# Batch attention as one stage: keys and values kept in SBUF, query blocks from last to first

### What does this kernel compute?

```python
def _L1_attn_ref(x, Wq, Wk, Wv):
    q = jnp.einsum('bsh,dh->bsd', x, Wq)
    k = jnp.einsum('bsh,dh->bsd', x, Wk)
    v = jnp.einsum('bsh,dh->bsd', x, Wv)
    kT = k.reshape(b, d, s)                    # a reshape, not a transpose
    scores = jnp.matmul(q, kT) / jnp.sqrt(jnp.float32(d))
    attn = jax.nn.softmax(scores, axis=0)      # over the batches
    tril = jnp.tril(jnp.ones((s, s), dtype=bool))
    attn_masked = jnp.where(tril[None, :, :], attn, jnp.float32(1e-09))
    return jnp.matmul(attn_masked, v)
x = x + _L1_attn_ref(_layernorm(x, axis=-1), Wq, Wk, Wv)
```

### Which lines change?

The two blocks become one, `batch_attention`. Keys are copied from PSUM straight to `k_all` and values to `v_all`, and both stay in SBUF. The queries of block 3 also stay; those of blocks 0 to 2 go to DRAM and come back in four parts of 512 KB, each asked for once its bank of the last scores with the old queries is written. The weights are loaded whole, by three transfers beside the first x, and split by ScalarE and VectorE in the same block. The pairs run from query block 3 to 0. The value projections of the last 4 batches run between the first four pairs' scores. A diagonal pair's scores get a mask of 2**100 added by one more matmul per bank, and 1e-9 is added to the diagonal's factor `rt` (128x128) and no longer to the weights (two halves of 128x1024); the sum over the batches is five additions that halve, instead of one strided reduction. GpSimd adds the values of the blocks that became unseen onto those of block 3 in place, so one matmul with the tile of 1e-9 serves all unseen blocks.

```diff
-    scratch = {k: nc.dram_tensor(f"{name}_{k}", (P, B * DC * S), F32, kind="Internal").ap() for k in "qkv"}
-    project(nc, name + "p", src, scratch, w)
-    attend_batch(nc, name + "s", src, dst, scratch, w)
+        queries = nc.dram_tensor(f"{name}_q", (P, NB - 1, B, DC, P), F32, kind="Internal").ap()
+        k_all = m.sbuf("k_all", B, DC, S)
+        v_all = m.sbuf("v_all", B, NB, D)
+        p_s = m.psum("p_s", B, P)
+        p_o = m.psum("p_o", RING, GB, D)
+        raw = [k_all[:, B - 1 - n, :, 0:D] for n in range(3)]
+        p_tr, p_q = (p_s[:, 8 * k:8 * k + 8].rearrange("p (c x) s -> p c (x s)", c=DC) for k in range(2))
+        p_k = p_o[:, 0:2].rearrange("p r g d -> p r (g d)")
+        p_vs = [p_o[:, 2 * k:2 * k + 2].rearrange("p r g d -> p (r g) d") for k in (1, 0)]
+        blocks = [(qb, jb) for qb in reversed(range(NB)) for jb in range(qb + 1)]
...
+                load(0)
+                sp.dma_start(ident[:], w["ident"]).then_inc(s_id, 16)
+                for n, k in enumerate(("bq", "bk", "bv")):
+                    sp.dma_start(raw[n], w[k].rearrange("(c p) d -> p c d", p=P)).then_inc(s_w, 16)
+                load(1)
+                load(2)
...
+                for n in range(B):
+                    a_q.wait(sp, at_(n), "row")
+                    sp.dma_start(queries[:, :, n].rearrange("p g c s -> p g (c s)"),
+                                 qT[n % 2][:].rearrange("p g c s -> p g (c s)")).then_inc(s_qs[n % 2].sem, 16)
+                    if n + 5 < B:
+                        norm.d_h.wait(sp, at_(n + 2))
+                        load(n + 5)
...
+                def queries_for(qb):
+                    for k in range(4):
+                        t_s.wait(sp, at_(last_of[qb + 1]), str(k))
+                        sp.dma_start(q_blk[:, 4 * k:4 * k + 4], queries[:, qb, 4 * k:4 * k + 4]).then_inc(s_q[k].sem, 16)
+
+                def put(qb, some):
+                    for g in some:
+                        n = group_of[qb, g]
+                        d_y.wait(sp, at_(n))
+                        sp.dma_start(rows_of(dst, n), yt[n % 2][:]).then_inc(s_y[n % 2], 16)
+                        if n + 2 < NB * G:
+                            load_x(n + 2)
...
+                def scores(n):
+                    qb, jb = blocks[n]
+                    for k in range(4):
+                        if n:
+                            d_sub.wait(pe, at_(n - 1), str(k))
+                        if jb == 0 and qb < NB - 1:
+                            s_q[k].wait(pe, at_(NB - 2 - qb))
...
+                        if jb == qb:
...
+                            pe.matmul(p_s[:, 4 * k:4 * k + 4, :], one_r[:],
+                                      mask_r[:].unsqueeze(1).to_broadcast([P, 4, P]), start=True, stop=False)
+                        for b in range(4 * k, 4 * k + 4):
+                            for c in range(DC):
+                                last = pe.matmul(p_s[:, b, :], k_all[:, b, c, jb * P:(jb + 1) * P], q_blk[:, b, c, :],
+                                                 start=c == 0 and jb != qb,
+                                                 stop=c == DC - 1 and (jb != qb or b % 4 == 3))
+                        t_s.mark(last, str(k))
+
+                def outputs(qb, some):
+                    d_w.wait(pe, at_(last_of[qb]), "mul")
+                    g_w.wait(pe, at_(last_of[qb]))
...
+                    for g in some:
+                        n = group_of[qb, g]
+                        if n >= RING:
+                            d_y.wait(pe, at_(n - RING))
+                        if qb < NB - 2:
+                            g_v.wait(pe, at_((NB - 3 - qb) * G + g))
+                        for i in range(GB):
+                            b = g * GB + i
+                            steps = [(at[order[qb, jb] % AT][:, b, :], jb) for jb in range(qb + 1)]
+                            if qb < NB - 1:
+                                steps.append((unseen[:], NB - 1))
...
+                turn_h(0)
+                for n in range(B):
+                    query(n)
+                    if n + 1 < B:
+                        turn_h(n + 1)
+                    key(n)
+                    if n < B - LATE:
+                        value(n)
+                pe.wait_ge(s_z, 1)
+                for n in range(LATE):
+                    scores(n)
+                    value(B - LATE + n)
+                scores(4)
+                outputs(3, range(0, 4))
+                scores(5)
+                outputs(3, range(4, G))
+                scores(6)
+                scores(7)
+                outputs(2, range(0, 4))
+                scores(8)
+                outputs(2, range(4, G))
+                scores(9)
+                outputs(1, range(G))
+                outputs(0, range(G))
...
+                def gather(qb, some):
+                    for g in some:
+                        b = g * GB
+                        total = v_all[:, b:b + GB, NB - 1, :]
+                        t_o.wait(pool, at_(group_of[qb, g]))
...
+                        g_v.mark(pool.tensor_tensor(total, total, v_all[:, b:b + GB, qb, :], ALU.add))
...
-                    d_w.mark(dve.tensor_reduce(sm[:], x, AX.X, ALU.add), "sum")
+                    a_e.wait(dve, at_(n), "1")
+                    d_w.mark(dve.tensor_tensor(e[:], a[:, 0:4, :], a[:, 4:8, :], ALU.add), "1")
+                    for k in (2, 3):
+                        a_e.wait(dve, at_(n), str(k))
+                        d_w.wait(dve, at_(n), str(k - 1))
+                        d_w.mark(dve.tensor_tensor(e[:], e[:], a[:, 4 * k:4 * k + 4, :], ALU.add), str(k))
+                    d_w.wait(dve, at_(n), "3")
+                    d_w.mark(dve.tensor_tensor(e[:, 0:2], e[:, 0:2], e[:, 2:4], ALU.add), "4")
+                    d_w.wait(dve, at_(n), "4")
+                    d_w.mark(dve.tensor_tensor(e[:, 0], e[:, 0], e[:, 1], ALU.add), "sum")
...
+                        d_rt.mark(dve.tensor_tensor(rt[:], rc[:], tri[:], ALU.mult), "tri")
...
+                        d_rt.mark(dve.tensor_tensor(rt[:], rt[:], fill[:], ALU.add), "fill")
...
-                    if jb == qb:
-                        d_w.wait(dve, at_(n), "mul")
-                        d_diag.mark(dve.tensor_tensor(x, x, fill[:].unsqueeze(1).to_broadcast([P, HB, P]), ALU.add), "fill")
...
+                for n in range(5):
+                    weigh(n)
+                output(3, range(0, 4))
+                weigh(5)
+                output(3, range(4, G))
+                weigh(6)
+                weigh(7)
+                output(2, range(0, 4))
+                weigh(8)
+                output(2, range(4, G))
+                weigh(9)
+                output(1, range(G))
+                output(0, range(G))
```

More of the change, by code:

```diff
@@ L106, in matmul_split @@
     return pe.matmul(out, lh, rh, start=False, stop=stop)
[L109 to L156, removed]
 class Norm:
@@ L1606 @@
 NB = S // P
+MASK = 2.0 ** 100
 def batch_attention(nc, name, src, dst, w):
-    scratch = {k: nc.dram_tensor(f"{name}_{k}", (P, B * DC * S), F32, kind="Internal").ap() for k in "qkv"}
-    project(nc, name + "p", src, scratch, w)
-    attend_batch(nc, name + "s", src, dst, scratch, w)
-def project(nc, name, src, scratch, w):
     with ExitStack() as ctx:
         m = Memory(nc, ctx, name)
[L1620 to L1624, removed]
-        ident, half = m.sbuf("ident", P), m.sbuf("half", 1)
[L1626 to L1636, removed]
@@ new lines, in batch_attention @@
+        tri, fill, unseen = (m.sbuf(k, P) for k in ("tri", "fill", "unseen"))
+        xo = [m.sbuf(f"xo{k}", GB, D) for k in range(2)]
+        xt = []
+        norm = Norm(m, NB, lambda t: xt[t.step % 3], half)
+        with ExitStack() as early:
+            e = Memory(nc, early, name + "p")
+            hT_hi = [e.sbuf(f"hT{b}h", DC, S, dt=F32R) for b in range(B)]
+            xt.extend(e.sbuf(f"xt{k}", NB, D) for k in range(3))
+            h = e.sbuf("h", NB, D)
+            qT = [e.sbuf(f"qT{k}", NB - 1, DC, P) for k in range(2)]
+            wq, wk = ([e.sbuf(f"w{n}{k}", DC, D, dt=F32R) for k in "hl"] for n in "qk")
+            e.sbuf("gap", DC, D)
+            hT_lo = [e.sbuf(f"hT{k}l", DC, S, dt=F32R) for k in range(LATE)]
+            wv = [e.sbuf(f"wv{k}", DC, D, dt=F32R) for k in "hl"]
@@ L1637, in project @@
+        p_vs = [p_o[:, 2 * k:2 * k + 2].rearrange("p r g d -> p (r g) d") for k in (1, 0)]
+        s_c, s_id, s_z = m.sem("s_c"), m.sem("s_id"), m.sem("s_z")
+        s_w, s_hi, s_lo = m.sem("s_w"), m.sem("s_hi"), m.sem("s_lo")
+        s_ld = [m.track(f"s_ld{k}", inc=16) for k in range(3)]
+        s_qs = [m.track(f"s_qs{k}", inc=16) for k in range(2)]
+        s_q = [m.track(f"s_q{k}", inc=16) for k in range(4)]
+        s_x, s_y = ([m.sem(f"s_{n}{k}") for k in range(2)] for n in "xy")
         t_hT, a_hT, d_hT = m.track("t_hT"), m.track("a_hT"), m.track("d_hT")
@@ L1638, in project @@
         t_q, t_k, t_v = m.track("t_q"), m.track("t_k"), m.track("t_v")
```

(210 more changed lines are left out.)

216 lines of the change are left out of this document (44 added, 172 removed).

### What did one profiled run look like?

The page is one execution under the profiler, slowest core; times in us unless marked ns, Lnnn a source line. Parts: engine busy times, 40 slices in busy tenths (PEclk is TensorE's granted clock), DMA queues, the critical chain, the costliest instruction groups (busy, mean ns, idle before and its releaser), DMA issues. The chain is left out here.

```text
span 4185.1 us, 81386 instructions
## 1 busy us (share of the span) xinstructions
PE 3888.7 (93%) x29160; PEld 3341.3 (80%) x29160; DVE 3261.2 (78%) x7831; ACT 2939.0 (70%) x7539; POOL 2083.4 (50%) x1678
## 2 busy tenths in 40 slices
PE   7999999999799999999996999999999797969889
PEld 6888888888678888888875888888888675868766
DVE  7888888888578787877776888888888676546577
ACT  6888888888588888888885888888888532221033
POOL 7888888888411110111105888888888510102210
PEclk9999999999899999999998999999999998989989
DMA  1000000000100000000002000000000122577222
GB/s 63 16 16 21 16 16 16 16 16 14 47 7 22 12 22 12 22 22 12 17 7 68 16 21 16 16 16 16 16 16 19 37 81 80 187 228 209 91 89 81
DMA packets 174899, 179.61 MB, mean 43 GB/s; under 512 B 9216, under 2 KB 167200, under 8 KB 174496
## 3 DMA queue, kind: packets, MB, share of 16 engines
q1 hardware_dynamic: 174496, 174.40, 13.3%
HBM read 98.87 MB, written 75.50 MB: 42 GB/s over the span
## 5 line engine op out<-in xcount | busy, mean ns | idle before, releaser
L346 POOL TENSOR_TENSOR f_grid<-f_sim 128x1024 f32<-128x1024 f32 x512 | 969.2, 1910 | 0.0
L1399 ACT ACTIVATE a_ex<-a_p_s,a_mneg 128x128 f32<-128x128 f32 x2048 | 728.5, 410 | 145.0 <-DVE a_mneg L1453 145.0
L732 DVE SCALAR_TENSOR_TENSOR f_p_u<-f_grid,f_te,f_p_dot 128x1024 f32<-128x1024 f32 x512 | 653.3, 1276 | 112.6 <-PE f_p_dot L106 66.1
L354 POOL TENSOR_TENSOR f_q<-f_q 128x1024 f32<-128x1024 f32 x256 | 607.8, 2385 | 122.6 <-ACT f_q L604 120.4
L741 DVE SCALAR_TENSOR_TENSOR f_q<-f_p_u,f_rz,f_grid 128x1024 f32<-128x1024 f32 x512 | 650.9, 1271 | 0.4
L585 ACT ACTIVATE f_grid<-f_grid,f_negm 128x1024 f32<-128x1024 f32 x512 | 559.1, 1142 | 0.0
L1399 ACT ACTIVATION_READ_ACCUMULATOR a_ex<-a_p_s,a_mneg 128x1 f32 x2048 | 510.9, 249 | 0.0
L489 PE MATMUL f_p_y<-f_eup,f_wT 128*128 128x256 f32 x2048 | 472.9, 379 | 0.0
L484 PE MATMUL f_p_y<-f_wdn,f_hs 128*128 128x256 f32 x2048 | 468.4, 382 | 0.0
L489 PEld LDWEIGHTS f_p_y<-f_eup,f_wT 128*128 128x128 f32 x2048 | 388.6, 190 | 57.6
L484 PEld LDWEIGHTS f_p_y<-f_wdn,f_hs 128*128 128x128 f32 x2048 | 378.8, 190 | 49.7
(11 more groups left out here) (370 smaller groups left out, 9950.2 us busy)
## 6 DMA issues: line engine op xcount, KB each, us to landing
x_f<-f_yt SPq DMA_DIRECT2D x64, 256.0 KB, 2.2
f_xt<-x SPq DMA_DIRECT2D x32, 256.0 KB, 2.9
a_xt<-x_f SPq DMA_DIRECT2D x16, 512.0 KB, 3.9
x_a<-a_yt SPq DMA_DIRECT2D x16, 512.0 KB, 2.9
f_xt<-x_a SPq DMA_DIRECT2D x32, 256.0 KB, 2.9
c_xt<-x_f SPq DMA_DIRECT2D x16, 512.0 KB, 4.8
x_c<-c_yt SPq DMA_DIRECT2D x16, 512.0 KB, 3.1
b1p_xt<-x_c SPq DMA_DIRECT2D x16, 512.0 KB, 4.5
```

Source lines behind the costliest of these rows:

```text
L346: g_grid.mark(pool.tensor_tensor(grid[v][:, hd, :].rearrange("p (i j) -> p i j", i=XROWS), sx[:, hd, :].unsqueeze(2).to_broadcast([P, XROW ...
L354: g_pair.mark(pool.tensor_tensor(q[v][:, 2 * k, :], q[v][:, 2 * k, :], q[v][:, 2 * k + 1, :], ALU.add), f"{v}{k}")
L732: d_mask.mark(dve.scalar_tensor_tensor(out=p_u[:], in0=grid[v][:, hd, :], scalar=te[:, v, hd, TOP - 1:TOP], in1=p_dot[:], op0=ALU.is_ge, o ...
L1399: last = act.activation(ex[t.step % 2][:, i, n, :], p_s[i][:, n, :], ACT.Exp, bias=mneg[:, i, n:n + 1], accum_out=z[t.step % 2][:, i, n:n ...
```

### How fast was the old version?

| what | us |
|---|---|
| time before, median of 3 (4188.52 to 4189.17) | 4188.78 |
| the profiled execution's own time | 4186.9 |
| its span | 4185.1 |
| first transpose of `project` | 3561.3 |
| last copy of values in `project` ends | 3727.5 |
| VectorE starts on the first scores | 3756.5 |
| VectorE starts on the last output group | 3971.1 |
| TensorE busy in the whole span (93%) | 3888.7 |
| VectorE busy in the whole span (78%) | 3261.2 |

### What was predicted before the run?

The prediction took TensorE to bound the attention, so its work and waits count. Its terms, -33 - 13 - 26 - 6 - 4 + 4 (mask matmuls) + 10 = -68 us, gave about 4120 us, with a range of 4101 to 4139 us.

### Faster or slower?

The kernel now needs 1.8% less time.

The kernel takes 4111.97 us (median of 4 runs, 4109.14 to 4114.02) against 4188.65 us before (4 runs): a ratio of 0.9817, with a 95% interval of 0.9800 to 0.9834, so 76.7 us less. The profiled execution took 4114.02 us with a span of 4112.2 us, and 72.9 us of span separate the two traces. TensorE is busy for 3868.2 us instead of 3888.7: its busy time fell by 20.5 us, and the larger part of the 73 us is time in which it stood still.

A forecast was written before the change was run, and what follows sets the result against it.

The forecast's parts named there:

- Queries and keys no longer brought back from DRAM ahead of the attention and between query blocks: Attention: TensorE's 33.4 us of waits for queries go, as block 3 and keys stay in SBUF; minus 33 us.
- The wait of 15.2 us for GpSimd's second pass: Diagonal pairs: TensorE's wait for GpSimd's second pass goes with the pass, about 2 us stay; minus 13 us.
- Half of the products with 1e-9: Output matmuls with the 1e-9 tile, 51.5 us: 48 instead of 96 products; minus 26 us.
- a paced end: Last 16 output groups: two buffers for x and y, shorter matmuls, so store, load and addition pace them; plus 10 us.
- The opening of the stage: Opening of 17 us, in which TensorE has 0.64 us of work, should lose about 6 us.
- The projections' small waits: Projections: TensorE's small waits there should shrink by about 4 us.
- The value projections of the last four batches: Attention: the last 4 values fill time in which TensorE waits for maxima, so cost little; no term in the sum.
- The cheaper sum on VectorE: Sum over the batches, 3.66 us per pair before: lies mostly beside TensorE, so counted as nothing.
- The clock at half speed: Attention: gaps between pairs hold the clock at 0.50, roughly 170 us of matmuls double; near 4270 us, slower chance 0.02.

### Why the time came out 8 us below the forecast

The main cause of the gain is that TensorE no longer stands still for what is brought back from DRAM. Before, keys, values and queries went to DRAM and came back, and in the attention TensorE waited 21.2 and 12.2 us for queries and 3.3 us for values. Behind these waits its granted clock was 0.50 at first, the lower of its two levels (1.2 of 2.4 GHz): the first two blocks of scores took 8.99 and 10.31 us instead of the 7.31 us of full clock, and the first two sets of output matmuls 6.6 us instead of 3.5. Together this is 44.5 of the 75.4 us by which the stage got shorter in the traces. A run isolates the first wait: sending only the first pair's keys and queries through DRAM again made the changed kernel 23.7 us slower, 20.4 us of it the wait and 2.0 us the slower scores behind it.

Three other pieces were put back one by one in the changed kernel: one matmul per unseen key block, 14.8 us more; the values of the last four batches in the projection loop, 12.4 us more; weights first and x behind them at the opening, 10.1 us more. With the 23.7 us these are 61.0 us, but they are not 61.0 of the 76.7 us of gain: that they add up was not tried, and the values are worth 12.4 us only in the new order (see below). The second wait for queries (12.2 us) and the wait for the last pair's weights (15.2 us) are gone in the trace of after and were not isolated. Against them stand the mask matmuls (a diagonal pair took 11.4 us where its neighbours took 10.5 us, so some 3.7 us for four).

Point by point, by the terms of the sum:

- **Queries and keys no longer brought back from DRAM ahead of the attention and between query blocks, 33 us less for both waits.** Right for the waits: 33.4 us in two pieces are gone, and the first alone measured 23.7 us. What hides the later loads is not shown. They are split in four parts now, each asked for when its PSUM bank of scores is written; but before, too, the loads of the last two query blocks, whole ones of 2 MB, caused no wait, since output groups stood between. The term left out what the waits did to the clock (7.8 us) and the wait for values (3.3 us).
- **The wait of 15.2 us for GpSimd's second pass, 13 us less because the pass is gone.** This step failed in its reason, though the wait did go. The kernel before with only the second passes of VectorE and GpSimd over the diagonal's weights removed gained 3.9 us, and TensorE still waited 12.1 us. The wait was the chain of the last pair from its difference on, and that began 4.69 us late, until TensorE had read the last weights from the tile that it writes. What takes the wait away is, by the traces, the order: with query blocks from last to first the last pair stands alone for its block, its tile has long been free, and the eight output groups of the block ahead, 2.6 us of matmuls each, run while VectorE works on it. That was not tried alone, and neither was one more tile.
- **Half of the products with 1e-9, 26 us less, and 10 us more for a paced end.** Together right: 16 us forecast, 14.8 measured (12.5 in the stage). Singly both terms were too large. 48 matmuls that start 0.43 us apart (3.45 us for a group of eight) are 20.6 us, where half of the row's busy time gave 26. Busy time overstates a row of overlapping matmuls: after, the 48 products that are left show as 28.6 us. And leaving out the loads of x in the last 16 groups gave 6.2 us, not 10.
- **The opening of the stage, 6 us less.** The mechanism was right and the size too small, and this is the largest error that nothing cancelled. It measured 11.9 us in the traces, and 10.1 us when the old opening was put back. The forecast looked at the 17 us stretch in which TensorE was idle, but not at what stood in it: 3.6 us of clears, then the weights, and x only asked for at 3552.5 us, behind all of them, though nothing in the norm needs weights.
- **The projections' small waits, about 4 us.** Too small. That stretch got 15.9 us shorter. With the last four values put back it is 8.0 us longer again, so 7.9 us are the rest: a batch takes 9.4 us instead of 10.0 us there. Part of it is TensorE's wait for the normed rows, 6.1 us before and 0.5 us in that run.
- **The value projections of the last four batches, moved between the scores of the first pairs, "cost little".** The sum put nothing for them, and that is right only because two omissions cancel. Their leaving takes 8.0 us from the projections, which the sum did not count. But the idle time that they fill is not in the kernel before, where TensorE was busy for 83.94 of 84 us from 3841 to 3925 us. The new order opens it: the first four pairs follow each other with no output groups between, and with the values taken out TensorE waits 3.11 us for VectorE ahead of each of four blocks of scores, where it waits 0.2 us with them. The sum did not count these gaps either. So the 12.4 us by which the kernel got slower with the values moved back (9.8 us in the stage) are what they save in the new order, and not a gain over the kernel before.
- **The cheaper sum on VectorE, counted as nothing.** Not tried. In the first four pairs TensorE, with scores and a late value, is busy for 10.3 us and VectorE for 9.7 us of each 10.5 us.

By place, the sum has 6 us for the opening, 4 us for the projections and 58 us for the attention with its outputs; the traces show 11.9, 15.9 and 47.6 us. The two larger errors, 11.9 us too little and 10.4 us too much, nearly cancel, which is luck, and the opening's 5.9 us stay. So the number came nearer than the steps.

The clock at half speed, named as the strongest way to a slower kernel, did not come about: granted were 0.84 and 0.88 from 3748 to 3841 us before, 1.00 over the next 84 us and 0.82 at the end, and 1.00, 0.97 and 0.97 after. (Its price was also added up too low: 170 us on top of 4120 are 4290 us, not 4270.) With the late values taken out of the gaps it fell to 0.87 in two of the first four pairs.

### What carries over to other kernels?

A wait's releaser in a profile is the last link of a chain; before its removal is booked as a gain, look at how long the engine had been idle when that link began (12 of 15.2 us here). When work is moved into idle time, ask whether that idle time is in the kernel before or is opened by the change itself: here the new order opened 12.4 us, and the moved values filled them. To a wait belongs what the clock loses behind it (2.0 us behind one of 20.4 us here). Independent loads belong ahead of everything, in the order in which they are used.

### What did the runs show of the hardware?

With TensorE idle for 3.11 us ahead of each of four pairs, the granted clock fell in two of the four: 0.87 over a stretch of 13 us, and 9.02 instead of 7.41 us for the same scores. With 2.9 us of other matmuls in that place it was 1.00 throughout. The Trainium skill says in "TensorE: Matmul & The Clock Gate", section "What's actually happening", that a gate passes all or half of the pulses of a 2.4 GHz clock according to how busy the array has lately been, so that it runs at 2.4 or 1.2 GHz; the trace agrees, since pieces of 1 us of that stretch show 0.50 at first and 1.00 later.

Of two passes of VectorE over 128x1024 in SBUF, the product took 1.23 us (it began just ahead of GpSimd's), and the addition behind it 3.24 us, while GpSimd's product still ran until 3937.4 us. From that moment to the addition's end at 3938.5 us is 1.1 us, near the product's 1.23 us. The Trainium skill says in "SBUF — State Buffer", section "SBUF: two separate sides", that VectorE and GpSimd take turns at a shared pair of ports, each for a whole instruction, when VectorE reads two inputs in SBUF and GpSimd reads SBUF too; the trace agrees, as both engines' passes read two inputs there.
